# Reordering the fetches, the returns and the last route of a two-pass mixture-of-experts block

### What does this kernel compute?

```
x = x + 0.5 * ffn(layernorm(x))
x = x + attention(layernorm(x))        # causal, one head of 128, softmax
x = x + 0.5 * ffn(layernorm(x))

ffn(n):  probs = softmax(n @ router_w.T)            # 8 experts
         pick the two largest, divide by their sum   # cw: weight per token and expert
         h = gelu(n @ w1[e]);  y = h @ w2[e]         # 128 -> 512 -> 128
         out = sum over the two picked experts of cw * y
```

### What does the change do?

1. `final_rows` is one DRAM tensor per half; the row numbers written into the rows start at 0 for each.
2. GpSimd fetches all 14 packs before any return. A fetch of the first step's second half waits for the transposition that frees its own place in `xb_first`; from pack 4 on it waits for the fetch of the pack that used its semaphore before; and packs 3 to 12 wait for counts of first products (`FETCH_WAITS`). The returns of group 1 start when the stores have landed, and the later quarters wait for 31, 34 and 36 first products.
3. `ranks(2)` stands between the query products and the value products of `project(1)`; VectorE copies the value products after five pieces of `route(2)` instead of three. `gates(2)` moves from the last expert phase to the first two units of the second attention.
4. In the last expert phase the logits of group 4 come at place 3 instead of 4, its ranks at place 5 instead of 7, and VectorE's pieces at places 0, 3, 4 (two), 5, 6 and 7 instead of one at each place.
5. `scatter(3)` comes before all `store_final`.

```
-        final_rows = nc.dram_tensor("final_rows", (GROUPS * ROWS + MAX_BLOCKS * P, D), F32).ap()
+        final_rows = [nc.dram_tensor(f"final_rows{g}", (ROWS + MAX_BLOCKS * P, D), F32).ap() for g in range(GROUPS)]
...
-        LOGITS_BESIDE = 4
-        RANKS_BESIDE = 7
+        LOGITS_BESIDE = 3
+        RANKS_BESIDE = 5
+        LAST_PIECES = {0: 1, 3: 1, 4: 2, 5: 1, 6: 1, 7: 1}
...
-        FIRST_RETURN = 11
-        FIRST_RETURN_WAITS = (29, 33, 37, 41)
-        FETCHED_AMID = ((11,), (12, 13), (), ())
+        FETCH_WAITS = {3: 1, 4: 3, 5: 6, 6: 8, 8: 15, 9: 18, 10: 20, 11: 23, 12: 26}
+        FIRST_RETURN_WAITS = (31, 34, 36)
         LAST_SCATTER_WAITS = {3: 12, 6: 15}
-        RETURNED_AHEAD = 2
+        RETURNED_AHEAD = 0
...
             def load_final(g):
-                tiles = final_rows[g * ROWS:(g + 1) * ROWS, :].rearrange("(p n) d -> p (n d)", p=P)
+                tiles = final_rows[g][0:ROWS, :].rearrange("(p n) d -> p (n d)", p=P)
...
-                    pool.iota(xn_numbered[g][k][:, :, D], [[TOP, GT]], base=g * ROWS + k, channel_multiplier=TOP * GT,
+                    pool.iota(xn_numbered[g][k][:, :, D], [[TOP, GT]], base=k, channel_multiplier=TOP * GT,
...
-            pool.iota(numbered[:, :, D], [[1, MAX_BLOCKS]], base=GROUPS * ROWS, channel_multiplier=MAX_BLOCKS,
+            pool.iota(numbered[:, :, D], [[1, MAX_BLOCKS]], base=ROWS, channel_multiplier=MAX_BLOCKS,
...
-                if n > 2:
-                    pool.wait_ge(xT_ready, n - 1)
+                if g:
+                    pool.wait_ge(xT_ready, pack_of(blocks_of(n)[-1] - MAX_BLOCKS) + 1)
+                if n >= FETCH_SEMS:
+                    pool.wait_ge(x_fetched[n % FETCH_SEMS], 16 * transfers_until(n - FETCH_SEMS, 0, FETCH_SEMS))
+                if n in FETCH_WAITS:
+                    pool.wait_ge(h_ready, FETCH_WAITS[n])
...
-                        final_rows, bass.IndirectOffsetOnAxis(ap=row_of[:, b:b + 1], axis=0),
+                        final_rows[group_of_pack(n)], bass.IndirectOffsetOnAxis(ap=row_of[:, b:b + 1], axis=0),
...
-            for n in range(FIRST_RETURN):
+            for n in range(PACKS):
                 gather_in(n)
             returning = gather(0)
             for i in range(GT // 2):
-                pool.wait_ge(h_ready, FIRST_RETURN_WAITS[i])
+                if i:
+                    pool.wait_ge(h_ready, FIRST_RETURN_WAITS[i - 1])
                 some_of(returning, TOP * GT // 4)
-                for n in FETCHED_AMID[i]:
-                    gather_in(n)
...
             pieces = route(2)
-            for _ in range(3):
+            for _ in range(5):
                 next(pieces)
             copy_values(1)
             rest(pieces)
-            attend(1, lambda u: None)
-
-            pieces = chain(rstd_of(GT, GT), normalise(NORM_OF_ROUTE[3]), gates(2), iter([None]), route(3))
+            pieces = gates(2)
+            attend(1, lambda u: next(pieces, None))
+
+            pieces = chain(rstd_of(GT, GT), normalise(NORM_OF_ROUTE[3]), route(3))
...
             def beside_last(s):
-                if s < MAX_BLOCKS:
-                    next(pieces, None)
+                for _ in range(LAST_PIECES.get(s, 0)):
+                    next(pieces)
...
-            def project(a):
+            def project(a, between=lambda: None):
...
                     nc.tensor.matmul(q_ps[h][:], qk_w[:], nT[a][:, h, :], start=True, stop=True).then_inc(q_written[h], 1)
+                between()
...
-            project(1)
-            ranks(2)
+            project(1, between=lambda: ranks(2))
```

### What did one profiled run look like?

One profiled execution on the slowest core, in us unless ns is written; L12 is line 12 of the kernel. 1 busy time (PEld: TensorE's weight loads), 2 busy tenths in 40 slices (PEclk: granted clock), 3 DMA queues, 4 the chain that ended last, 5 costly groups with the idle time before them and its releaser, 6 DMA issues.

```text
span 315.9 us, 6013 instructions
## 1 busy us (share of the span) xinstructions
PE 246.4 (78%) x1985; PEld 229.9 (73%) x1985; DVE 140.2 (44%) x538; ACT 143.4 (45%) x279; POOL 167.0 (53%) x196
## 2 busy tenths in 40 slices
PE   1603999999999969899498880889995999999700
PEld 0503899999999959567276560889994999999700
DVE  4589257422113334758984664454110111343305
ACT  3332765555556631446322550746554365564300
POOL 4705777374457760277171774013777775555740
PEclk9999999999999997899857797799999799999965
DMA  7980423322246751212000111411114422422115
GB/s 203 341 213 25 118 78 51 61 87 76 83 157 197 145 197 35 66 53 57 18 0 0 44 51 52 118 42 52 50 55 116 125 83 82 157 67 72 48 68 173
DMA packets 31613, 29.37 MB, mean 93 GB/s; under 512 B 3608, under 2 KB 26016, under 8 KB 31584
## 3 DMA queue, kind: packets, MB, share of 16 engines
q1 hardware_dynamic: 25552, 18.21, 19.0%
q0 software_dynamic: 4992, 10.25, 12.4%
q10 hardware_dynamic: 1040, 0.52, 0.6%
HBM read 15.69 MB, written 13.28 MB: 92 GB/s over the span
## 4 chain that ended last, share of the span: by engine, by line
PE 56%; DVE 13%; POOL 12%; DMA 9%; issue 7%; ACT 1%; POOLq 0%; SPq 0%; DVEq 0%; ACTq 0%
PE bank L1099 21%; PE bank L1111 21%; POOL slots_in L468 5%; POOL y_rows L480 3%; PE bank L1087 3%; DVE xs L896 3%; PE bank L1151 2%; POOL xb_first L457 2%; PE bank L1050 2%; PE bank L1034 2%; PE bank L1154 2%; DMA xb_pack<-slots_in 2%; DMA y_rows<-slots_out,slot_of 1%; DMA slots_in<-xn_numbered,slot_of 1%; DMA router_rows<-in_L_ffn_router_w 1%
## 5 line engine op out<-in xcount | busy, mean ns | idle before, releaser
L1099 PE MATMUL bank<-xT_pack,w_block 128*128 128x128 f32 x736 | 100.5, 282 | 5.7 <-DVE xT_pack L850 5.7
L1111 PE MATMUL bank<-w_sb,act 128*128 x736 | 98.1, 279 | 0.2 <-issue 0.2
L1099 PEld LDWEIGHTS bank<-xT_pack,w_block 128*128 128x128 f32 x736 | 92.4, 198 | 6.6 <-DVE xT_pack L850 6.6
L1111 PEld LDWEIGHTS bank<-w_sb,act 128*128 128x128 f32 x736 | 90.5, 195 | 0.8 <-issue 0.7
L566 ACT ACTIVATE act<-bank 128x512 f32<-128x512 f32 x92 | 54.9, 597 | 77.9 <-PE bank L1099 77.8
L560 ACT COPY w_block<-w_sb 128x512 f32 x92 | 56.0, 613 | 16.6 <-issue 8.9
L457 POOL DMA_INDIRECT xb_first<-xn_rows,row_in x46 | 44.8, 974 | 34.2 <-DVE row_in L819 15.9
L480 POOL DMA_INDIRECT y_rows<-slots_out,slot_of x32 | 30.4, 951 | 26.8 <-DMA slots_out<-yb_pack 17.7
L468 POOL DMA_INDIRECT slots_in<-xn_numbered,slot_of x32 | 30.8, 961 | 16.9 <-issue 8.8
L850 DVE COPY xT_pack<-bank 128x512 f32<-128x512 f32 (+2 forms) x28 | 16.6, 594 | 51.2 <-PE bank L1087 51.1
L494 POOL DMA_INDIRECT final_rows<-xb_first,row_of x23 | 22.0, 958 | 28.7 <-DVE xb_first L869 22.3
(11 more groups left out here) (123 smaller groups left out, 253.6 us busy)
## 6 DMA issues: line engine op xcount, KB each, us to landing
w_sb<-in_L_ffn_w SPq DMA_DIRECT2D x8, 512.0 KB, 7.8
xb_pack<-slots_in SPq DMA_DIRECT2D x10, 258.0 KB, 2.9
slots_out<-yb_pack SPq DMA_DIRECT2D x10, 256.0 KB, 2.7
slots_in<-numbered SPq DMA_DIRECT2D x6, 387.0 KB, 4.8
y_rows<-final_rows SPq DMA_DIRECT2D x8, 256.0 KB, 4.1
xs<-in_L_attn_x SPq DMA_DIRECT2D x4, 256.0 KB, 4.0
out<-xs SPq DMA_DIRECT2D x8, 128.0 KB, 1.8
xb_first<-xn_rows,row_in POOLq DMA_INDIRECT x46, 2.9
```

Of the source, the lines that this page charges most:

```text
L1099: mm = nc.tensor.matmul(h_of(c)[:, q * P:(q + 1) * P], w1_block[c % WIDE_BUFS][:, q * P:(q + 1) * P], xT_pack[n % 2][:, j * P:(j + 1) * P] ...
L1111: mm = nc.tensor.matmul(y_ps[n % 2][:, j * D:(j + 1) * D], act[c % WIDE_BUFS][:, q * P:(q + 1) * P], w2_sb[:, bass.ds(at + q * D, D)], sta ...
```

### What were the times without the change?

| | |
|---|---|
| median of 3 runs | 315.94 us (314.13 to 319.44) |
| the profiled execution | 317.9 us, of which the span is 315.9 us |
| TensorE matmuls busy | 246.4 us, 78% of the span |
| GpSimd busy | 167.0 us, 53% |
| ScalarE, VectorE busy | 143.4 and 140.2 us, 45% and 44% |
| mean granted TensorE clock | 0.926 of full speed |
| first expert phase on TensorE | 31.4 to 129.0 us |
| attention of half 0 and of half 1 | 137.4 to 151.3 and 170.8 to 188.6 us |
| second expert phase on TensorE | 197.8 to 298.2 us |

### Faster or slower?

New time over old: 0.967, so faster.

The changed kernel takes 305.95 us (median of 4 runs, 304.1 to 307.05) beside 317.37 us for the kernel before (4 runs, 314.13 to 319.44): a ratio of 0.967, 95% interval 0.956 to 0.977. Every ratio here is taken over the runs that lie within 1.5% of the fastest of their kernel. The forecast was 305.0 us, 301.8 to 309.5. The profiled execution took 305.88 us, its span 303.7, with a mean granted clock of 0.929; before it was 317.9, 315.9 and 0.926.

What follows compares the result with a forecast made beforehand. TensorE, 56% of the chain of waits, bounds the kernel wherever it is fed. Terms 5.2+2.9+2.8 = 10.9 took the profiled 317.9 us to 307.0, or 305.0 against the runs' median of 315.94; range 301.8 to 309.5.

Steps and rivals of the forecast that it cites:

- part 3: Last expert phase: group 4's route sooner and its scatter ahead of the stores; 2.8 us less, bounds 0 and 4.6.
- The returns' timetable: First expert phase: with all fetches first, returns follow without a gap, first at 89.4, twelfth at 103.1 instead of 111.33.
- Part 1's term of 5.2: First expert phase: fetches before returns remove the stall before block 43 and the half clock behind it; 5.2 us, bounds 3.2 and 5.2.
- Rival D: First phase: returns land so late beside the table fills that VectorE still waits; gain 5.7, 310.2 us; chance 0.06.
- Part 2's term of 2.9: Between the phases: ranks of group 3 ahead of value products start scatter and first turn 2.9 us sooner; bounds 1.9 to 2.9.
- 4.6 − 1.8 = 2.8: Last phase: 4.6 us from sooner turn 21 and full clock behind it, less 1.8 for half clock after the 3.0 us wait.
- the hold of the scatter: Last phase: GpSimd idles about 2 us within the last scatter, waiting for TensorE's product 12.
- turn 21's wait: Last phase: TensorE's stall of 3.91 us before turn 21 shrinks to 0.2, under 1 us as the sign.
- the spell's 1.8: Last phase: one more spell of half clock behind the new 3.0 us wait before block 49, costing 1.8 us.
- the upper bound of 4.6: Last phase: gain if the wait before block 49 costs no clock, 4.6 us.
- the sooner route: Last phase: group 4's `over` at 212.3 instead of 214.25, slots at 214.7 instead of 216.6, scatter from 215.4, not 220.23.
- Rival B: Last phase: the new 3.0 us wait before block 49 doesn't take the clock down; gain 12.7, 303.2 us; chance 0.22.

Runs made afterwards that it cites:

- the split alone: Only final_rows split into one tensor per half, on the kernel before: 317.5 us, ratio 0.996.
- 52 filling products: Changed kernel with two pick pieces behind the copy block 49 waits for, plus 52 idle products ahead of the transposes between the attentions: 304.7 us, ratio 0.9596.
- part 1 alone: All 14 packs fetched ahead of the returns, on the kernel before: 312.26 us, ratio 0.9797.
- part 2 alone: Ranks of group 3 between query and value products, gates not moved, on the kernel before: 315.96 us, ratio 0.991.
- the old places: Changed kernel with logits, ranks, pieces and gates(2) put back, last scatter still ahead of all stores: 306.91 us, ratio 0.9683.
- the wait filled: Changed kernel with 40 idle bf16 products on TensorE in the wait before block 49: 302.88 us, ratio 0.955.
- part 3 alone: Split final_rows, sooner logits and ranks, moved pieces and gates, last scatter ahead of stores, on the kernel before: 314.07 us, no ratio.
- no line of first products: Changed kernel without FETCH_WAITS and without the returns' waits for products: 305.56 us, ratio 0.9634.

### Why was the prediction right?

Against the kernel before it said 10.9 us less; the medians say 11.4, the two spans 12.2. The mechanism held part by part; that the sum came so close is in part luck. In the spans a term that it did not have brought 1.6 us, part 3 brought 0.9 less than entered, and start and end of the kernel another 0.6 net. The 305.0 also stood on a median of 315.94 for the kernel before, which with a fourth run is 317.37. Step by step:

1. **The returns' timetable held.** With the 1.2 us earlier start added back, the first return starts at 89.5 (forecast 89.4), the twelfth at 103.4 (103.1), and the phase ends at 123.9 (123.7). Part 1's term of 5.2 was measured as 5.2 in the spans, though the forecast's own working, 3.2 and 11.2 − 9.05, gives 5.3 to 5.4, and its 123.7 goes by that; alone it brought 6.5 (5.2 to 7.8). Rival D is out.
2. **A term was missing in part 1.** The query products of the first attention ran at half clock before and at full clock now, 1.6 us by the later starts. They did so in nine of ten profiles with part 1 and in one of four without it, so the two seem to go together. But the kernel with the split alone had full clock without part 1, and the one with 52 filling products had 3.19 us with it, so this is a tendency, and its mechanism is not shown.
3. **Part 2's term of 2.9** was 3.0 in the spans and 2.9 (1.8 to 3.9) alone. The wait at turn 14 fell from 9.11 to 7.74 and is still for the load. Attention did not end too late: VectorE's norm pieces ended 2.9 us ahead of the turn, where the forecast had counted on 1.
4. **Part 3 is the term that was mis-sized, in two ways.** In the forecast, the 1.43 us wait before block 49 kept its clock and the 3.0 us wait was to lose it: 4.6 − 1.8 = 2.8. The wait (2.71), its half clock, the hold of the scatter (2.42 against about 2) and turn 21's wait (0.43, forecast under 1) all came. Against the execution that was profiled, which kept its clock behind the 1.43 us, part 3 gained 1.9 instead of 2.8: with turn 14 held at 197.75, turn 21 came at 244.2, where 241.9 and the spell's 1.8 make 243.7, and the half clock that went behind turn 21 was worth 1.5 (by the starts), not 2.0. And that execution was not the usual one. The old wait kept its clock in one profiled execution of five: with part 1 alone, part 2 alone, the split alone and the old places, the same 1.43 us is followed by half clock. Turn 14 to turn 21 took 46.8 us in the profile of before, which was spared, and 48.4 to 49.3 in the three others that have the stores ahead of the scatter; with part 3 it takes 45.4 to 46.5. Against these three part 3 gains 2 to 4 us up to turn 21, and the 1.5 behind it besides; alone it measured 4.7 by medians, just above the upper bound of 4.6, but from runs that lie 7 us apart.
5. **What part 3's gain comes from was put wrongly in one place.** The forecast gave the sooner route a share: slots at 214.7 instead of 216.6. Relative to turn 14, `over` came at 214.3, no sooner than before (214.25) and 2.0 later than the forecast's 212.3, which did not carry its own spell of half clock into the route; with the wait filled it came at 213.0. The scatter started at 217.4 (forecast 215.4, before 220.23) and was then held for product 12. With the old places and the scatter ahead, turn 21 comes as soon (45.9 us behind turn 14), and the kernel is 0.5 to 2.0 us slower by the ratios. What surely pays is the scatter's place ahead of the stores.
6. **Rival B** had the price about right and did not come: without the half clock turn 21 comes 1.7 us sooner (filled wait; 1.8 forecast, 2.7 by medians), but the 2.7 us wait lost the clock in each of the four profiles that have it unfilled (the changed kernel twice, part 3 alone, no line of first products). The Trainium skill, TensorE: Matmul & The Clock Gate, § What's actually happening, has a gate that counts freely, from which the forecast took that one wait may be caught or missed. The 1.43 us wait, caught four times and spared once, agrees with that; why so short a wait is caught at all, or whether the thin work ahead of it has a share, no run here settles.

**Open.** The parts measured alone add up to 14.1 us, the whole to 11.4 and 11.8. Part 3's four runs span 7 us, which is enough to account for it, but an overlap of the parts is not excluded. Edit 4 was not run without edit 5, so the two are told apart only by the kernel with the old places.

### What carries over to other kernels?

Read a wait's price from several executions before using it as a baseline: a clock spell that one profile shows or spares is worth 1 to 2 us either way. Where pieces of side work are placed sooner, look which copy they now stand ahead of: moving two picks behind it brought another 3.5 us. Filling an idle stretch with throw-away products paid in one place of three here: in the wait before block 49, where the clock was all that changed behind it. In the other two the half clock only came later.

### What was unexpected of the hardware?

A wait of 1.43 us amid half-filled work was followed by a granted clock of 0.50 in four profiled executions of five, and 0.78 us in the same place by full clock in four of four; 2.40 us of small bf16 products in the 2.71 us wait kept it full. GpSimd's indirect transfers, back to back, start 1.24 to 1.27 us apart in every kernel, a few 1.3 to 1.5, whichever tensor they write.
